# Attention scores over all 128 rows, with each head's keys padded by zeros, in a loop that also carries the next heads' projections

## The diff under test

The keys of a pair are kept in two tiles, one per head, each with the head's keys in its own 64 rows and zeros in the other 64. The queries of both heads stay in one tile. A score product takes all 128 rows of a key tile and of the query tile; the zero rows leave out the other head. The exchanged copies, their DMAs and the wait for them are gone. VectorE writes the keys of each 512-token group in two instructions of 64 rows instead of one of 128, and zeroes the unused rows once per layer.

```diff
@@ -168,7 +168,7 @@
         "k3", "k3n",
         "inv_pe", "inv_dve", "inv_act", "z2", "sv", "svn", "svb", "lm", "lme", "sx", "sxe", "mm", "res",
         "wq", "wqt", "wqe", "wqs", "wql", "wsl", "fbd", "xf", "am", "r1", "bb", "sc", "spl0", "spl1", "spl2", "spl3", "z", "evs",
-        "par", "bv", "swp", "sc_s", "exp", "pv", "pvc", "pvt", "pvn", "wo", "h", "hg", "w2", "spa", "rda",
+        "par", "bv", "sc_s", "exp", "pv", "pvc", "pvt", "pvn", "wo", "h", "hg", "w2", "spa", "rda",
         "rdb", "out")}
 
     def close(**counts):
@@ -1184,9 +1184,7 @@
 
         stL = ExitStack()
         QAB = [sb("cQAB%d" % i + L, [128, T], BF16, stL) for i in range(2)]
-        KAB = [sb("cKAB%d" % i + L, [128, T], BF16, stL) for i in range(2)]
-        QBA = [sb("cQBA%d" % i + L, [128, 1024], BF16, stL) for i in range(2)]
-        KBA = [sb("cKBA%d" % i + L, [128, T], BF16, stL) for i in range(2)]
+        KPAD = [[sb("cKPAD%d%d" % (i, hh) + L, [128, T], BF16, stL) for hh in range(2)] for i in range(2)]
         VB = [sb("cVB%d" % i + L, [128, 2080], BF16, stL) for i in range(2)]
         psS = [ps("cpsS%d" % i + L, [128, 1024], F32, stL) for i in range(2)]
         psV = [ps("cpsV%d" % i + L, [128, 512], F32, stL) for i in range(2)]
@@ -1200,9 +1198,6 @@
 
         def vhalf2(p, g, hh):
             return VB[p % 2][:, hh * 1040:(hh + 1) * 1040].rearrange("p (t y) -> p t y", t=NTT)[:, g * 4:(g + 1) * 4, 0:64]
-
-        def odd(ap, i):
-            return ap.rearrange("p (a b n) -> p a b n", a=2, b=2)[:, :, i, :]
 
         def att_out(h, half, b):
             return BIG[:, :].rearrange("p (t d) -> p t d", t=NTT)[:, half * 8 + b * 4:half * 8 + b * 4 + 4, h * 64:(h + 1) * 64]
@@ -1243,19 +1238,6 @@
                 g.dma_start(out=WBUF[:, :].rearrange("p (c n) -> p c n", c=NCH), in_=by_chunk(bwo[l])
                             ).then_inc(sem["wo"].h, 16)
 
-            @block.sync
-            def _(sp):
-                for p in range(NCH):
-                    sp.wait_ge(*sem["qke"].at(8 * p + 4))
-                    q, qx, k, kx = QAB[p % 2], QBA[p % 2], KAB[p % 2], KBA[p % 2]
-                    sp.dma_start(out=qx[64:128, :].rearrange("p (a n) -> p a n", a=2), in_=odd(q[0:64, :], 1)
-                                 ).then_inc(sem["swp"].h, 16)
-                    sp.dma_start(out=qx[0:64, :].rearrange("p (a n) -> p a n", a=2), in_=odd(q[64:128, :], 0)
-                                 ).then_inc(sem["swp"].h, 16)
-                    sp.wait_ge(*sem["qke"].at(8 * p + 8))
-                    sp.dma_start(out=kx[64:128, :], in_=k[0:64, :]).then_inc(sem["swp"].h, 16)
-                    sp.dma_start(out=kx[0:64, :], in_=k[64:128, :]).then_inc(sem["swp"].h, 16)
-
             @block.tensor
             def _(t):
                 def qk_part(p, i, tg, c0, c1):
@@ -1292,13 +1274,10 @@
 
                 def sample(p, r):
                     if r < 2:
-                        rows = slice(r * 64, (r + 1) * 64)
                         if r == 0:
                             t.wait_ge(*sem["qke"].at(8 * p + 8))
-                        else:
-                            t.wait_ge(*sem["smp"].at(4 * p + 1))
-                        m = t.matmul(psp[1][:, r * 128:(r + 1) * 128], KAB[p % 2][rows, 0:T:16],
-                                     QAB[p % 2][rows, 0:T:16], start=True, stop=True)
+                        m = t.matmul(psp[1][:, r * 128:(r + 1) * 128], KPAD[p % 2][r][:, 0:T:16],
+                                     QAB[p % 2][:, 0:T:16], start=True, stop=True)
                     elif r == 2:
                         t.wait_ge(*sem["mx"].at(2 * p + 1))
                         m = t.transpose(psp[1][0:2, 256:384], SM[:, SM_MISC:SM_MISC + 2], IDF[:, :])
@@ -1327,14 +1306,11 @@
                     h, half, kb = s // 32, s // 16 % 2, s % 16
                     p = h // 2
                     kc = slice(kb * 128, (kb + 1) * 128)
-                    if h % 2 == 0:
-                        lo = (KAB[p % 2][0:64, kc], QAB[p % 2][0:64, half * 1024:half * 1024 + 512])
-                        hi = (KBA[p % 2][64:128, kc], QBA[p % 2][64:128, half * 512:(half + 1) * 512])
-                    else:
-                        lo = (KBA[p % 2][0:64, kc], QBA[p % 2][0:64, half * 512:(half + 1) * 512])
-                        hi = (KAB[p % 2][64:128, kc], QAB[p % 2][64:128, half * 1024 + 512:(half + 1) * 1024])
-                    t.matmul(psS[s % 2][:, 0:512], lo[0], lo[1], start=True, stop=True)
-                    t.matmul(psS[s % 2][:, 512:1024], hi[0], hi[1], start=True, stop=True).then_inc(sem["sc_s"].h)
+                    for i in range(2):
+                        m = t.matmul(psS[s % 2][:, i * 512:(i + 1) * 512], KPAD[p % 2][h % 2][:, kc],
+                                     QAB[p % 2][:, half * 1024 + i * 512:half * 1024 + (i + 1) * 512],
+                                     start=True, stop=True)
+                    m.then_inc(sem["sc_s"].h)
 
                 for i in range(2):
                     for tg in range(4):
@@ -1346,7 +1322,7 @@
                 for s in range(NST):
                     p, j = s // 64, s % 64
                     if j == 0:
-                        t.wait_ge(*sem["swp"].dma(4 * (p + 1)))
+                        t.wait_ge(*sem["qke"].at(8 * (p + 1)))
                     if s >= 2:
                         t.wait_ge(*sem["exp"].at(s - 1))
                     scores(s)
@@ -1382,11 +1358,13 @@
             def _(v):
                 def qk_out(p, i, tg):
                     v.wait_ge(*sem["qk"].at(8 * p + 4 * i + tg + 1))
-                    dst = (QAB, KAB)[i][p % 2]
-                    v.scalar_tensor_tensor(out=dst[:, tg * 512:(tg + 1) * 512], in0=psp[tg % 2][:, :],
-                                           scalar=GB[:, 32 + 8 * i + p:33 + 8 * i + p],
-                                           in1=T2K[:, tg * 512:(tg + 1) * 512], op0=ALU.add, op1=ALU.mult
-                                           ).then_inc(sem["qke"].h)
+                    for hh in range(2):
+                        r = slice(hh * 64, (hh + 1) * 64) if i else slice(0, 128)
+                        if i or hh == 0:
+                            m = v.scalar_tensor_tensor(out=(KPAD[p % 2][hh] if i else QAB[p % 2])[r, tg * 512:(tg + 1) * 512],
+                                                       in0=psp[tg % 2][r, :], scalar=GB[r, 32 + 8 * i + p:33 + 8 * i + p],
+                                                       in1=T2K[r, tg * 512:(tg + 1) * 512], op0=ALU.add, op1=ALU.mult)
+                    m.then_inc(sem["qke"].h)
 
                 def v_out(p, g):
                     v.wait_ge(*sem["vp"].at(4 * p + g + 1))
@@ -1425,6 +1403,9 @@
                                             .unsqueeze(2).broadcast_to([128, 4, 64]), op=ALU.mult)
                     m.then_inc(sem["pvn"].h)
 
+                for i in range(2):
+                    for hh in range(2):
+                        v.memset(KPAD[i][hh][(1 - hh) * 64:(2 - hh) * 64, :], 0.0)
                 v.wait_ge(*T2_READY)
                 v.wait_ge(*BVD)
                 for i in range(2):
@@ -1453,7 +1434,7 @@
                                 v_out(p + 1, u // 8)
                 normalise(31)
         stL.close()
-        close(wa=64, wb=64, wc=64, wd=64, we=64, wf=64, qk=64, qke=64, vp=32, vev=32, ones=1, smp=32, mx=16, negc=8, swp=512,
+        close(wa=64, wb=64, wc=64, wd=64, we=64, wf=64, qk=64, qke=64, vp=32, vev=32, ones=1, smp=32, mx=16, negc=8,
               sc_s=512, exp=512, pv=512, pvn=32)
 
         project("pc4" + L, lambda tt, c: BIG[:, tt * 1024 + c * 128:tt * 1024 + (c + 1) * 128], sem["wo"])
```

## The computation

```python
xl = _ln(x, ln1_g, ln1_b)
q = (xl @ wq + bq).reshape(b_, s_, NH, DPH)      # NH = 16, DPH = 64
k = (xl @ wk + bk).reshape(b_, s_, NH, DPH)
v = (xl @ wv + bv).reshape(b_, s_, NH, DPH)
...
q = q / math.sqrt(DPH)
probs = jax.nn.softmax(jnp.einsum('bqhd,bkhd->bhqk', q, k), axis=-1)
att = jnp.einsum('bhqk,bkhd->bqhd', probs, v).reshape(b_, s_, h_)
```

## Where the time went without the edit

| | |
|---|---|
| time, median of 3 runs | 2960.57 us (2955.81 to 2961.82) |
| profiled execution | 2962.8 us, span 2961.2 us |
| spans of the cores | 2944.6 to 2961.2 us |
| mean granted clock | 0.967 to 0.970 |
| busy: TensorE, ScalarE, VectorE | 90%, 57%, 26% |
| loop of layer 0, first score product to last exponential | 656.3 to 1181.0 us |
| loop of layer 1 | 1785.6 to 2310.9 us |
| 700 to 1100 us: exponentials, ScalarE idle | 390, 2.4 us |

### Profiler output for the unedited kernel

One profiled execution on the slowest core, in us unless ns is written; L12 is line 12 of the kernel. 1 busy time (PEld: TensorE's weight loads), 2 busy tenths in 40 slices (PEclk: granted clock), 3 DMA queues, 4 the chain that ended last, 5 costly groups with the idle time before them and its releaser, 6 DMA issues. The chain is left out here.

```text
span 2961.2 us, 58952 instructions; the slowest of 8 cores (2944.6 to 2961.2 us)
## 1 busy us (share of the span) xinstructions
PE 2654.5 (90%) x23920; PEld 1391.6 (47%) x23920; DVE 774.8 (26%) x1709; ACT 1688.7 (57%) x1884; POOL 223.8 (8%) x191
## 2 busy tenths in 40 slices
PE   0799967769999997899999979999998889999977
PEld 0467643345555554454444445555554444444433
DVE  3333354942222220320000042222221240000038
ACT  5321125649999999453043048999999653023034
POOL 1100002330000000000000000000000000000013
PEclk9999978989999999999999989999999999999989
DMA  9900011241111102055565531211102056556532
GB/s 222 72 2 2 2 30 57 91 74 23 27 23 23 30 13 30 1 70 74 77 80 72 78 41 30 32 26 27 23 13 37 1 121 118 76 73 83 73 78 107
DMA packets 170151, 157.69 MB, mean 53 GB/s; under 512 B 81440, under 2 KB 151328, under 8 KB 169760
## 3 DMA queue, kind: packets, MB, share of 16 engines
q0 software_dynamic: 144560, 92.28, 26.5%
q1 hardware_dynamic: 25328, 61.63, 6.8%
HBM read 214.71 MB, written 18.88 MB: 79 GB/s over the span
## 5 line engine op out<-in xcount | busy, mean ns | idle before, releaser
L1378 ACT ACTIVATE XTMPF<-cpsS_l,cNEGC 128x1024 bf16<-128x1024 f32 x1024 | 1043.2, 1141 | 4.9 <-PE cpsS_l L1337 3.5
L1526 PE MATMUL dpsF_l<-XNFM,WBUF 128*128 128x512 bf16 x2048 | 443.0, 379 | 7.8 <-DMA WBUF<-bw 4.3
L1321 PE MATMUL cpsV_l<-cVB_l,XTMPF 128*128 128x65 bf16 x8192 | 417.2, 195 | 1.7 <-ACT XTMPF L1378 1.7
L1321 PEld LDWEIGHTS cpsV_l<-cVB_l,XTMPF 128*128 128x128 bf16 x8192 | 301.0, 98 | 218.7 <-issue 218.7
L1272 PE MATMUL cpsp_l<-XNFM,WBUF 128*128 128x512 bf16 x1024 | 310.4, 384 | 16.1 <-DMA WBUF<-bwq 16.1
L1526 PEld LDWEIGHTS dpsF_l<-XNFM,WBUF 128*128 128x128 bf16 x2048 | 199.6, 98 | 250.3 <-issue 9.4
L1550 ACT ACTIVATE cJUNKF_l<-X 128x1024 bf16<-128x1024 f32 x32 | 33.8, 1057 | 410.5 <-DVE X L1576 410.5
L1576 DVE SCALAR_TENSOR_TENSOR X<-dpsF_l,X 128x512 f32<-128x512 f32 x64 | 44.3, 691 | 785.6 <-PE dpsF_l L1508 785.6
L1508 PE MATMUL dpsF_l<-WBUF,BIG 128*128 128x512 bf16 x1024 | 222.3, 379 | 0.0
L1508 PE MATMUL dpsF_l<-WBUF,cHID_l 128*128 128x512 bf16 x1024 | 222.3, 379 | 0.0
L1336 PE MATMUL cpsS_l<-cQAB_l,cKAB_l 64*128 64x512 bf16 x512 | 197.0, 385 | 18.9 <-ACT XTMPF L1378 18.6
(11 more groups left out here) (269 smaller groups left out, 2783.8 us busy)
## 6 DMA issues: line engine op xcount, KB each, us to landing
WBUF<-bw POOLq DMA_DIRECT2D x64, 1024.0 KB, 11.2
X<-x SPq DMA_DIRECT2D x4, 2048.0 KB, 18.6
spill<-X SPq DMA_DIRECT2D x16, 512.0 KB, 2.6
cKBA_l<-cKAB_l SPq DMA_DIRECT2D x32, 256.0 KB, 3.6
XTMPF<-spill SPq DMA_DIRECT2D x16, 512.0 KB, 5.1
y<-X SPq DMA_DIRECT2D x16, 512.0 KB, 2.6
XNFM<-fw SPq DMA_DIRECT2D x4, 1024.0 KB, 17.2
BIG<-wqkv POOLq DMA_DIRECT2D x16, 256.0 KB, 27.3
```

The costliest lines, as they stand in the source:

```text
L1321: m = t.matmul(psV[i // 4][:, (i % 4) * 65:(i % 4 + 1) * 65], ut(s)[:, i * 128:(i + 1) * 128], VB[h // 2 % 2][:, (h % 2) * 1040 + kb * 65: ...
L1378: sc.activation(out=ut(s), in_=psS[s % 2][:, :], func=AF.Exp, bias=CNEGC[:, c:c + 1], scale=0.125).then_inc(sem["exp"].h)
L1526: m = t.matmul(psF[k % 4][:, :], WBUF[:, o:o + 128], fm(c, half * 1024 + tg * 512, 512), start=(c == 0), stop=(c == NCH - 1))
```

## Expected

It took TensorE and ScalarE as almost balanced in the head loops, TensorE setting the 40 projection steps by a hair and ScalarE most others. Terms of +4, -4 and +1.5 us came to practically nothing: 2962 us, range 2948 to 2978.

## Measured

Run time stayed within half a per cent, up by 0.39%.

| | before | after |
|---|---|---|
| time, median | 2960.57 us | 2972.3 us |
| profiled execution (slowest core's span) | 2962.8 (2961.2) us | 2971.8 (2970.2) us |
| loop, first to last exponential, median of cores and layers | 522.8 us | 529.2 us |
| mean granted clock of the cores | 0.967 to 0.970 | 0.967 to 0.973 |

Of the five executions of the kernel after, two were in a slower state, in which the cores of one die or of both show a lower granted clock (3188.0 and 3347.8 us); the ratio uses the other three, 2971.1 to 2972.3 us. The ratio after to before is 1.0039, 95% interval 1.0021 to 1.0057: slower, by 11.7 us of medians and clear of the noise. The two loops alone are 2 x 6.4 = 12.8 us longer, so the change costs its time where it acts. The granted clock in the loops is 1.00 before and after, but for dips of 3.4 us in the last pair on four cores of before.

The account below looks back on a forecast made before the run.

Parts of the forecast that it names:

- no change: Whole kernel: the sum comes to practically nothing, 2962 us; within 0.2% was given 0.42.
- The halved parallelism and the edges of the half-array pair cancel: Score products in the head loops: a step becomes 0.89 to 0.90 us, at most +0.01 on some 700 steps, +4 us.
- The samples give back 4 us: Sample products on full rows: perhaps 0.3 us saved for one of two per pair of heads, -4 us over both layers.
- The second key eviction adds 0.7 us before each loop: VectorE ahead of each head loop: the last key eviction becomes two of 0.75 us, adding about 0.7 us.
- The last pair of heads has 0.25 us of slack: Last pair of each loop: the exponential's slack of some 0.25 us is enough for the 0.21 us later score.
- Sum: +4 - 4 + 1.5: Whole kernel: +4 us from score steps, -4 from samples, +1.5 from the second key eviction; practically nothing.
- the strongest way to slower: Head loops: score 0.21 us later, two buffers don't cover uneven steps, 0.02 us per step makes 2980; slower 0.31.
- the likeliest case: Whole kernel: 2962 us expected, within 0.2%, chance 0.42.

## Afterwards

### Why the range held the time, and why "no change" was the wrong end of it

**The main cause.** A score buffer makes a round trip: its pair of products, ScalarE's start behind it, the exponential, the release, the next pair in the same buffer. There are two buffers, so the trip may not be longer than two steps. By the traces the trip was 0.39 (pair) + 0.10 (to ScalarE) + 1.11 (exponential) + 0.14 (to TensorE) = 1.74 us before, and is 0.60 + 0.10 + 1.11 + 0.14 = 1.95 us after, as the second product now runs behind the first. The steps beside the query and key projections take 0.89 us with one projection part and 1.10 us with two; two neighbours together took 1.79 to 2.25 us before, and more than half of them no more than 1.99. Before, the trip fitted under all of them, and ScalarE could make good a small delay; after, 0.04 us is left under 1.99, and a step of 0.89 us meets a buffer that is not free yet whenever the exponential ahead of it had started late. Pairs that start right behind the exponential rose from 21% to 36% of the steps (in steps 0 to 39 of the first seven pairs of heads from 3% to 25%), and each loop from 522.8 to 529.2 us. That it is this and not the rest was shown both ways: the changed kernel with ScalarE started 0.21 us earlier and the same TensorE work ran at 0.9997 of before (0.9983 to 1.0011), loop 523.2 us; the old kernel with ScalarE started 0.23 us later and nothing else changed ran at 1.0059 (1.0039 to 1.0080), loop 532.5 us (some 0.6 us of it a short fall of the granted clock in the last pair); with 0.33 us the loop took 543.2 us.

Point by point:

- *The halved parallelism and the edges of the half-array pair cancel, at most +0.01 us per step.* Right. A step with one part takes 0.89 us before and after. The half-array pair held TensorE for 0.33 us instead of 0.21, and the full product ahead of it for 0.31 instead of 0.21; on full rows both edges are gone. The Trainium skill, TensorEngine Tiling (Array Packing), Key Properties, says that changing the tiling mode drains TensorE; this trace agrees and has the price, 0.10 us ahead of the pair and 0.12 us behind it in each step.
- *The samples give back 4 us, the first of the two nothing.* Right for the two steps that hold them, which took 1.37 + 1.36 us and take 1.34 + 1.15: 0.24 us per pair of heads, 3.4 us over 14 pairs. The first gains little, since it waits for the second key eviction. But the loop didn't get it: the eight steps 40 to 47 became longer, 8.51 us instead of 8.39, because two steps without a sample wait for their score buffer (1.06 and 1.05 us instead of 0.89).
- *The second key eviction adds 0.7 us before each loop.* The sign was right, the size not: from the last key projection before the loop to the first score it is 0.4 us more (10.5 and 10.9 us, median of the cores). With one eviction instead of two each loop was 1.5 us shorter (527.7 against 529.2), and the whole ran at 1.0023 of before.
- *The last pair of heads has 0.25 us of slack, enough for a score 0.21 us later.* Right for that pair: 63.3 against 63.5 us. This was the step that failed when the rest was built on it. The slack was checked only where ScalarE sets an even pace; the sum then took the other 448 steps as if TensorE's work alone set them. There the steps are uneven, and the slack of a few tenths was what kept the unevenness from adding up. That term was put at zero and was 6.0 of the 6.4 us per loop, nearly all of the result: so much went when ScalarE was told 0.21 us earlier (529.2 to 523.2 us). It stood in the forecast as the strongest way to slower, priced at 0.02 us per step; measured were 12.8 us over 1024 steps, 0.0125 us each.
- *Sum: +4 - 4 + 1.5.* The three terms together were near the truth: with ScalarE told earlier, each loop of the changed kernel took 0.4 us more than before. With the missing term, 2 x 6.0 = 12 us for the later score, the sum comes near the measured 11.7 us. The 2972.3 us lie inside the range of 2948 to 2978, by grace of that rival; the likeliest case, 2962, was 10 us off, and "within 0.2%" had been given 0.42 against 0.31 for slower, which it was, by 0.39%.

What stays open: how the 6 us divide among single steps depends on how TensorE's uneven parts happen to fall; an even spread, or a third buffer, was not tried.

### What to carry to other kernels

Where two engines pass buffers to and fro, count two things for a change: the work of each engine per step, and the length of the round trip of one buffer against the steps that it has. Work can stay the same to 0.01 us while a result comes 0.2 us later, and that is enough to cost time when both engines are nearly full and the steps uneven. Small waits of this kind leave no gap in the busy times; count how many items pass in a fixed stretch (390 against 386 here) and look at how far behind its releaser each starts.

### What the runs showed of the hardware

- An exponential of 128x1024 scores is drawn 1.11 us long when it starts soon behind its scores, and longer, up to 1.37 us, in a run of exponentials that follow each other; such a run starts one every 1.00 us. By the modelled ends of the products, TensorE goes on 0.14 us behind an exponential's end, and ScalarE starts 0.10 us behind the end of a product that it waits for.
- Eight value products of 65 columns, each with its own weights of 128 columns, take 0.24 to 0.25 us, 0.03 us each, though each is drawn 0.19 us long.
- A 128-column sample product that reads every 16th column costs TensorE 0.23 us on full rows, and 0.37 us on 64 rows between full-row products; four projection products of the same width cost 0.22 us together among full-row products, and 0.32 us ahead of a 64-row pair.
- A key eviction on VectorE takes as long for 64 rows as for 128: 0.75 us for 128x512, and 1.51 us for the two of 64x512 that replace it.
- With the announcement 0.33 us later one core of eight lost its full clock during a loop: the clock was at its lower level for the last 75 us of the loop, which took 12.6 us more than on the other cores. From 2100 to 2200 us, at the full clock still, TensorE had been busy 96.6% by the modelled ends, as on another core that kept its clock. The kernel before had falls of 3.4 us in last pairs, the one after none; each made the loop 0.6 to 0.7 us longer. What makes the clock fall there wasn't tried.
- The loss grows faster than the delay: +0.23 us gave 9.7 us per loop, +0.33 us gave 20.4.
